# ScalarE's order in the tail: the last four copies of g ahead of the roundings for the MLP

### What does this kernel compute?

```python
def _cin_forward(x, weights, biases):          # x: (1024, 39, 16)
    x0 = x
    xk = x
    outs = []
    for idx, s in enumerate([128, 128, 128]):
        fk = fields[idx]                       # 39, 128, 128
        w = weights[idx].reshape(39, fk, s)
        out = jnp.einsum('bid,bjd,ijs->bsd', x0, xk, w) + biases[idx][None, :, None]
        outs.append(out)
        xk = out
    res = jnp.concatenate(outs[1:], axis=1)
    return jnp.sum(res, axis=-1)               # (1024, 256)
...
h = jnp.concatenate([z, dense_ctx], axis=1)    # (1024, 272)
h = jnp.maximum(h @ W_top1 + b_top1, 0.0)      # 512
h = jnp.maximum(h @ W_top2 + b_top2, 0.0)      # 256
y = h @ W_top3
```

### What was edited?

ScalarE's instruction list in the tail is put in another order. The four last `keep_g` (one per block of the last quad) stood behind the wait for the MLP's inputs and behind the roundings of the dense features and of their weights; now they stand ahead of all three waits. The roundings follow in the same order as before. No instruction is added or taken out, and no other engine's list changes.

```diff
                     nc.scalar.activation(zh[c][:, cols], z[:, cols], ACT.Copy).then_inc(mlp_rounded, 1)
 
+            for c in range(QBLOCKS):
+                keep_g(QUADS - 1, c, SEGQ - 1)
             act.wait_ge(mlp_in, 11 * 16)
             act.wait_ge(t_ready, QUADS * QBLOCKS * GROUPS)
             act.wait_ge(z_kept, SEGMENTS - 1)
             nc.scalar.activation(dense_r, dense.rearrange("p a n -> p (a n)"), ACT.Copy).then_inc(mlp_rounded, 1)
             nc.scalar.activation(wt1d_r, wt1d, ACT.Copy).then_inc(mlp_rounded, 1)
-            for c in range(QBLOCKS):
-                keep_g(QUADS - 1, c, SEGQ - 1)
             nc.scalar.activation(wt1h, wt1, ACT.Copy).then_inc(mlp_rounded, 1)
             round_z(0)
```

### Where does the old version spend its time?

How to read it: one execution, slowest core, us unless ns; L and a number is a source line. 1 busy time by engine, 2 the same in 40 slices (tenths; PEclk the granted TensorE clock), 3 DMA queues, 4 the chain that set the end, 5 groups by cost and what they waited for, 6 DMA issues and landing times.

```text
span 1320.8 us, 23691 instructions
## 1 busy us (share of the span) xinstructions
PE 1265.5 (96%) x5080; PEld 936.9 (71%) x5080; DVE 913.6 (69%) x1964; ACT 1150.5 (87%) x4193; POOL 662.1 (50%) x643
## 2 busy tenths in 40 slices
PE   1799999999999999999999999999999999999878
PEld 0477777777787777777787777777777777777554
DVE  2388777778647778778746778778746777776720
ACT  1599999999969999999959999999968999999912
POOL 7765555565525556555535655556534556411200
PEclk9899999999999999999999999999999999999979
DMA  6686677676637676676645676676655677665500
GB/s 180 179 188 142 146 157 156 145 154 145 150 69 160 146 157 142 148 159 144 149 98 127 146 157 148 145 157 142 143 118 118 146 152 149 142 136 112 99 23 0
DMA packets 97211, 180.76 MB, mean 137 GB/s; under 512 B 17019, under 2 KB 30096, under 8 KB 97148
## 3 DMA queue, kind: packets, MB, share of 16 engines
q0 software_dynamic: 48128, 103.38, 45.4%
q1 hardware_dynamic: 46632, 73.10, 16.9%
q10 hardware_dynamic: 2388, 3.60, 0.9%
HBM read 74.20 MB, written 5.12 MB: 60 GB/s over the span
## 4 chain that ended last, share of the span: by engine, by line
PE 90%; ACT 3%; DVE 2%; DMA 1%; POOL 1%; issue 1%; SPq 0%; POOLq 0%; DVEq 0%; ACTq 0%
PE pt L375 21%; PE pt L377 21%; PE pt L376 21%; PE pv L359 14%; PE px L396 5%; PE pg L385 5%; ACT m L521 2%; DVE m L667 1%; PE px L351 1%; PE pt L472 1%; DMA m<-m 1%; POOL looked L286 1%; DVE m L645 0%; DMA pairs<-wt_dram 0%; PE pt L409 0%
## 5 line engine op out<-in xcount | busy, mean ns | idle before, releaser
L521 ACT ACTIVATE m<-pt,x 128x128 f32<-128x128 f32 x3968 | 1080.5, 432 | 82.5 <-PE pt L377 59.4
L375 PE MATMUL pt<-w1h,vh 128*128 128x512 f32 (+1 forms) x1280 | 629.8, 492 | 2.7 <-DVE vl L634 1.8
L377 PE MATMUL pt<-w1h,vl 128*128 128x512 f32 (+1 forms) x1280 | 499.5, 390 | 0.0
L376 PE MATMUL pt<-w1l,vh 128*128 128x512 f32 (+1 forms) x1280 | 499.0, 390 | 0.0
L645 DVE SCALAR_TENSOR_TENSOR m<-pt,x,m 128x128 f32<-128x128 f32 x1024 | 288.0, 344 | 287.5 <-PE pt L377 259.2
L286 POOL DMA_INDIRECT looked<-tables_dram,idx_now x330 | 383.0, 1161 | 124.8 <-issue 109.0
L667 DVE TENSOR_TENSOR m<-m 128x512 f32<-128x512 f32 (+2 forms) x512 | 389.7, 761 | 16.7 <-DMA m<-m 3.6
L305 POOL DMA_DIRECT2D m<-m x128 | 124.2, 970 | 407.2 <-DVE m L645 313.0
L375 PEld LDWEIGHTS pt<-w1h,vh 128*128 128x128 f32 x1280 | 241.1, 188 | 109.5 <-issue 52.4
L376 PEld LDWEIGHTS pt<-w1l,vh 128*128 128x128 f32 x1280 | 242.1, 189 | 97.3 <-issue 50.3
L377 PEld LDWEIGHTS pt<-w1h,vl 128*128 128x128 f32 x1280 | 241.0, 188 | 51.9
(11 more groups left out here) (51 smaller groups left out, 225.7 us busy)
## 6 DMA issues: line engine op xcount, KB each, us to landing
m<-m POOLq DMA_DIRECT2D x128, 512.0 KB, 5.2
pairs<-xt_dram SPq DMA_DIRECT2D x224, 234.0 KB
m<-m POOLq DMA_DIRECT2D x128, 256.0 KB, 4.9
fields<-xt_dram SPq DMA_DIRECT2D x32, 234.0 KB
looked<-tables_dram,idx_now POOLq DMA_INDIRECT x330, 4.1
xt_dram<-looked SPq DMA_DIRECT2D x64, 53.6 KB
xrow<-xt_dram SPq DMA_DIRECT2D x32, 78.0 KB
xt_dram<-looked SPq DMA_DIRECT2D x32, 48.8 KB
```

The source lines that it names most:

```text
L375: pe.matmul(out, vh[:, par, pts], w1h[:, cols], start=True, stop=False)
L376: pe.matmul(out, vh[:, par, pts], w1l[:, cols], start=False, stop=False)
L377: pe.matmul(out, vl[:, par, pts], w1h[:, cols], start=False, stop=True).then_inc(t_ready, 1)
L521: ins = nc.scalar.activation(m[:, c % 2, leaf(i), :], pt[:, n % BANKS, k * S:(k + 1) * S], ACT.Copy, scale=x[:, par, c, i:i + 1])
```

### How long did it take before?

| | |
|---|---|
| time, median of 3 runs | 1324.02 us (1323.71 to 1325.09) |
| the profiled execution's own time | 1322.6 us |
| its span | 1320.8 us |
| TensorE busy (matmul) | 1265.5 us, 96% of the span |
| ScalarE busy | 1150.5 us, 87% |
| VectorE busy | 913.6 us, 69% |
| share of TensorE in the chain that ended last | 90% |

### What was predicted before the run?

The prediction took block 3's sum y to bound layer 2's start, 8.4 us earlier, with everything behind moving along: 1324.0 - 8.4 = 1315.6 us. With the clock's shifts it forecast 1315.4 us, 1313.5 to 1317.3 for 8 times in 10.

### Did it help?

The kernel now needs 0.76% less time.

The changed kernel took 1314.39 us (median of 4 runs, 1313.43 to 1314.95), beside 1324.18 us before (median of 4, 1323.71 to 1325.09). The ratio is 0.9924 with a 95% interval of 0.9907 to 0.9942: about 9.8 us less, clearly faster. The profiled execution after took 1314.52 us with a span of 1312.7 us, so the two traces lie 8.1 us apart.

What follows compares the result with a forecast made beforehand.

Steps and rivals of the forecast that it cites:

- The new bound: Last quad's block 3: its sum y, which VectorE ends at 1257.53 us, becomes the bound of layer 2's start.
- the predicted 1259.6: Layer 2's start in us: y's end 1257.53 plus block 3's matmuls, gaps and copy; 8.4 us earlier than before.
- Four links against one: Tail: copy 0 runs at about 1252.1 us, links take 2.02 us each, blocks 1 and 2 are copied by about 1256.5.
- The roundings stay hidden: ScalarE's roundings still start at 1259.87 us, take under 5 us with remainders, and hide behind layer 2's 18.55 us.
- The term that was mis-sized: the clock: Tail and layer 2: the clock, at 0.50 from 1254 us until layer 2 began, can shift the time some 1.5 us each way.
- The term for the Gram pair: Block 3's Gram matmuls, the last link: 1.42 us, 0.7 shorter if blocks 1 and 2 keep the clock up.
- The slower end that was feared: Clock at half through all of layer 2, 18.55 us becoming about 36: some 1333 us; chance of slower 0.02.

### Why was the prediction right, and which term was mis-sized?

**The main cause.** Each of the last quad's four blocks has its Gram matmuls, all into one PSUM tile, and ScalarE copies each result out to g; the next block's wait for that copy, and layer 2 for the fourth. These four copies stood in ScalarE's list behind a wait for the MLP's transfers that they did not need. The first of them had its data at 1250.31 us, and ScalarE had done its scalings by 1252.11, yet the copy ran only at 1261.44. TensorE could not go on without it, and idled for 11.6 us. The rows of before show ScalarE's wait and TensorE's (in brackets, with what ended it):

```profile
1259.87 1.06 ACT L589 ACTIVATE w1h<-pairs 96x1024 fp32r<-96x1024 f32 x1 [7.76 <-DMA pairs<-wt_dram]
1261.91 1.41 PE L385 MATMUL pg<-xd,y 128*128 128x320 f32 x2 [11.60 <-ACT g L528]
```

With the copies first, layer 2 starts at 1259.57 us of the span instead of 1267.98, and the time fell from 1324.18 to 1314.39 us. Putting back that wait alone, with the roundings still behind the copies, shows the cause: the kernel took 1322.81 us, so of 9.8 us only 1.3 were left (0 to 2.6 by the interval). Those 1.3 us, 1.5 in the traces, are what the roundings' place in the list was worth, near their own 1.06 + 0.52 us.

The overview page of the Trainium skill (Trainium Architecture — The Big Picture, section Inside one NeuronCore) says that each engine runs its own instruction stream and that engines meet only through semaphores. The trace agrees: a copy whose matmuls had ended at 1250.31 us ran at 1261.44, behind a wait of 7.8 us that concerned other instructions of the same list.

**The new bound.** The prediction said that y of the last block (block 3), the sum that its Gram matmuls read, would become the bound and that layer 2 would start at about 1259.6 us. The bound was right: block 3's Gram matmuls began 0.05 us behind the end of y. By the trace of the changed kernel alone this was close, since the copy of block 2 ended at 1256.65 + 0.44 = 1257.09 us, only 0.4 us ahead of y. With four extra matmuls in TensorE's gaps, which kept the clock at full rate (1312.64 us), the copy ended 1.6 us ahead of y, and the matmuls still waited for y. So by the chain of waits what is left ahead of those matmuls belongs to the last adding transfer and VectorE's additions.

That layer 2's start, 1259.57 us, met the predicted 1259.6 so closely is partly luck. The prediction took over the end of y from the trace of before, 7.92 us behind the start of block 0's Gram matmuls. In the changed kernel y ended 7.25 us behind it: VectorE's additions began 4.41 us behind the issue of the adding transfer that they waited for, before 5.08. But this execution also reached block 0's Gram matmuls 0.61 us later, which hid that. Counted from them, layer 2 began 9.0 us earlier than before (9.35 instead of 18.37 us), not 8.4. Why the transfer was quicker stays open; no run was made for it.

**Four links against one.** A link is a copy and the Gram matmuls that wait for it. The prediction let the first three copies and the Gram matmuls between them fall into time that had been idle. With the last copy alone back behind the transfer and the roundings the kernel took 1319.03 us: about half of the gain stays with only three copies moved. Of the 4.6 us lost again the traces put 3.0 on layer 2's later start and 1.3 on the longer half clock in it. One copy behind the wait costs less than four, because the links between them no longer follow the transfer one after the other.

**The roundings stay hidden.** The prediction said that the roundings for the MLP and their remainders, now behind the copies, would be done under layer 2. The last remainder for the first half of the MLP was done 12 us before layer 2 ended. They took 5.5 us (1260.61 to 1266.1), a little over the predicted 5, which cost nothing. From layer 2's end to the end of the span it is 34.29 us against 34.27 before.

**The term that was mis-sized: the clock.** The forecast of 1315.4 us took layer 2 at its 18.55 us, which begin at half clock, and allowed the clock 1.5 us each way: 0.7 for the last pair of Gram matmuls and 0.7 for layer 2 at full rate. In the trace layer 2 took 18.84 us, since the clock stayed at half (0.50, 1.2 GHz) until between 1262 and 1264 us: 0.3 us lost. At full rate throughout it took 16.84 and 17.07 us in the two kernels with extra matmuls in TensorE's gaps, 1.5 to 1.7 us less than 18.55, where the prediction had 0.7. (The term for the Gram pair was right: 1.45 us at half clock, 0.82 at full.) I had taken the 0.7 from the pace of the later matmuls in the trace of before (75 in 17.14 us, so 17.8 us for 78). That stretch still held slow ones, as the clock was at 0.75 on average between 1270 and 1272 us:

```profile
1269.39 17.14 PE L396 MATMUL px<-g,w 128*128 128x256 f32 x75
1270.00:1272.00 2.00, 2.00 (x9) 0.75 0.00 0
```

Neither moved the time out of the range. The medians lie 9.8 us apart, the traces 8.7 us in the stretch from block 0's Gram matmuls to layer 2's end (36.92 us before, 28.19 after). What makes up the rest is not shown; it lies within the interval of the ratio (7.7 to 12.3 us).

How typical that half clock is, one trace doesn't show. The traced execution had a mean granted clock of 0.992, the other three of the changed kernel 0.995. That would be some 8 us less at half clock in those (an estimate: twice 0.003 of 1312 us), and yet they took about the same time, 1313.43 to 1314.95 us beside 1314.52.

On TensorE's page of the Trainium skill (TensorE: Matmul & The Clock Gate) the section What's actually happening lists two states, an idle one at 1.2 and a busy one at 2.4 GHz. The rows agree: 0.50 and 1.00, with values between them only in stretches that hold a change.

**The slower end that was feared**, layer 2 at half clock all through at about 36 us, did not come: the longest seen was 20.10 us, with the last copy put back.

### What carries over to other kernels?

In an engine's list a wait holds everything behind it, also what another engine is starving for. In a tail, ask of each wait which later instruction really needs it, and put first the work whose consumer stands still; the gain ends where the next input comes late, so look up when that one is ready before you count it. Where a chain thins out to a few short matmuls, look up the granted clock for them and for the start of the dense work behind, and price it from rows at both rates.

### What did the runs show of the hardware?

The clock's fall and rise did not follow the gap alone. In the changed kernel TensorE was idle for 2.26 us ahead of block 1's Gram matmuls, and the clock was at 0.50 for them (1.41 us each pair). With the copy of block 3 put back behind the transfer the same gap of 2.26 us was there, and block 1's pair took 0.78 us at a clock of 1.00. The first row is of the changed kernel, the other two of that one:

```profile
1253.18 1.41 PE L385 MATMUL pg<-xd,y 128*128 128x320 f32 x2 [2.26 <-ACT g L528]
1253.94 0.78 PE L385 MATMUL pg<-xd,y 128*128 128x320 f32 x2 [2.26 <-ACT g L528]
1255.33 1.00 PE L385 MATMUL pg<-xd,y 128*128 128x320 f32 x2 [0.62 <-ACT g L528]
```

Extra matmuls that nothing uses did not slow the kernel and probably made it faster: with four of them, some 4 x 0.86 us of added work in idle time, the median was 1312.64 us (1311.95 to 1313.25) instead of 1314.39 (1313.43 to 1314.95), in separate comparisons against the same kernel before whose intervals overlap (0.9899 to 0.9932 and 0.9907 to 0.9942). From block 0's Gram matmuls to layer 2's end their traces took 25.80 and 28.19 us.
